# Reloading the attended rows in the attention drain instead of in the expert stage

## The chip, the cores and the metric

The kernel runs on one core of one Trainium2 chip. The metric is device microseconds of one launch: median of 3 runs 1348.06 us (1346.85 to 1348.44). PE is the matmul engine, PEld its weight loads, DVE the vector engine, ACT the scalar engine, POOL the GpSimd engine, SP the engine that issues most DMAs.

## The reference

The input is 128 x 128 token ids. Each token is embedded (three neighbouring table rows are added, width 128), normalised, and passed through a gated attention unit with squared ReLU; the sum is `h`. Then comes a transformer block on `layernorm(h)`, whose result is added to `h`:

```python
x = x + attn_out                      # x is layernorm(h): the "attended" rows
x2 = layernorm(x, ln2_g, ln2_b).reshape(B * S, H)
probs = softmax(x2 @ wr)              # 64 experts, top 2
...                                   # rows are put into 64 expert buffers, at most C = 1024 rows each
h_e = gelu(buf @ w1 + b1); y = h_e @ w2 + b2
return x + moe_out                    # and h + that
```

So the result is `h + attended + gated expert rows`. This text is about where `h + attended` is added up.

## The kernel before

`h` (`h_all`, 128 sequences of 128 x 128 f32) stays on chip for the whole run. The work has three stages in one program; every engine runs its own list, and semaphores order them.

**Front** (`embedding` and `front`): 32 groups of 4 sequences. The attention part is software pipelined: step `i` of 39 handles group `i` in its first layer and group `i-7` in its last. In step `i` DVE adds the attended rows of group `f = i-5` into `xa` (L1057), and SP stores them to DRAM (`attended`, L549) and, after every second group, zeroes 1 MB of the DRAM buffer `back` (L552). Steps 35 to 38 are the drain: no group is left in the first layers. There the routing of the last groups runs: logits, top 2 (L1031, L1035), `b_oh` (L1046), the ranks (POOL `b_ohs` L651, PE, DVE L1083 to L1102, which ends with the row addresses `b_sidx`), and POOL scatters the rows into `slots` with 8 indirect DMAs a step (L605). DVE ends the stage with the gate values (L1109 to L1120).

**Experts** (`experts_stage`): SP waits until every scatter has landed and the gates are done. Then for each of 64 experts it issues, in a ring of 4 buffers: the first 128 rows `x0` (L1215), the weights `w12` (L1219, 576 KB; those of experts 0 to 3 are loaded in the front), further rows `xl` if the expert has more than 128 (L1224), and `xs`, two sequences of attended rows (L1229, 128 KB). The weights of expert `e` are issued once `y0` of expert `e-4` is done. In step `i` PE does the first layer of expert `i-1` (`c_ph`, L1294), transposes `x0` of expert `i` (`c_px`, L1300), does the second layer of expert `i-2` (`c_py`, L1305), and then the further rows of expert `i-1` (L1256, L1268, L1277). DVE in step `i`: `xt0` (L1382), `d0` (L1384), the join `h += xs` of expert `i-1` (L1391), `y0` of expert `i-2` (L1394), the further rows (L1364, L1373). POOL scatters results into `back` (L1419). From expert 4 on, the steps stand in a hardware loop, four to a turn, for SP, PE, ACT and DVE.

**Combine** (`combine_stage`): loads `back`, scales by the gates and adds to `h`.

Of the kernel before, what the change touches and what calls it, by code (L numbers as in the profile page):

```python
# [14 lines left out]
F32 = mybir.dt.float32  # L15
# [3 lines left out]
ALU = mybir.AluOpType  # L19
# [3 lines left out]
P = 128  # L23
VOCAB = 8000
TAPS = 3
SEQS = 128
G = 4
GROUPS = SEQS // G
# [3 lines left out]
E = 64  # L32
# [17 lines left out]
def after(eng, sem, value):  # L50

    if not isinstance(value, int) or value > 0:
        eng.wait_ge(sem, value)


def settle(eng, s):


    eng.sem_inc(s.settled, 1)
# [43 lines left out]
def embedding(nc, s, ins, ctx, held):  # L103
# [51 lines left out]
    LOADS = 5  # L155
    LAG = 5
    CUT = 112
# [248 lines left out]
    stage.sync, stage.gpsimd, stage.tensor, stage.scalar, stage.vector = sync, gpsimd, tensor, scalar, vector  # L406
    stage.steps = GROUPS + LAG
    stage.h1_done, stage.zeroed, stage.r_done, stage.vb_done = h1_done, zeroed, r_done, vb_done
# [3 lines left out]
def in_turn_of(emb, steps, over):  # L412
    def in_turn(first, second):

        for i in range(emb.steps):
            first(i)
            if i >= emb.steps - over:
                second(i - emb.steps + over)
        for i in range(over, steps):
            second(i)  # L420
    return in_turn


def front(nc, s, ins, held):
    own_place = ExitStack()
    place = own_place

    def sb(name, shape, dt=F32):
        return place.enter_context(nc.sbuf_tensor("b_" + name, shape, dt))
# [4 lines left out]
    def sem(name):  # L434
        return held.enter_context(nc.semaphore("b_" + name))
# [9 lines left out]
    side = sb("side", [P, 4])  # L445
# [15 lines left out]
        emb = embedding(nc, s, ins, embed_place, held)  # L461
    s.b1 = held.enter_context(nc.sbuf_tensor("b1", [P, E * FC], F32, side="right"))
    s.warm = held.enter_context(nc.sbuf_tensor("warm", [P, 1], F32, side="right"))
    s.w12 = [held.enter_context(nc.sbuf_tensor(f"w12_{i}", [P, 2 * FF + P], F32, side="right")) for i in range(4)]
    with ExitStack() as place:
        zeros = sb("zeros", [P, BACK_PART])
# [42 lines left out]
        pv_ps, u_done, ta_ps, rd_done, att_done = (sem(x) for x in ("pv_ps", "u", "ta_ps", "rd", "att"))  # L509
        at_ps, at_done, wo_ps, xa_done = (sem(x) for x in ("at_ps", "at", "wo_ps", "xa"))  # L510
        kept_off = [sem(f"kept_off{i}") for i in range(4)]
        bn2_done, mv2_done = sem("bn2"), sem("mv2")
        n2_done, token_done, choice_done, x2_ps, x2_done, lg_ps, lg_done = (
            sem(x) for x in ("n2", "token", "choice", "x2_ps", "x2", "lg_ps", "lg"))
# [6 lines left out]
        LOADS = 5  # L521
        EARLY, MADE = 3, 14
        OVER = 4
        LAG = 7
        SCATTERS = 2 * G
        M_EVEN, M_ODD, ONE_EVEN, ONE_ODD = range(4)
# [3 lines left out]
        def pair_cols(r, half):  # L530
            return slice(r * 512 + half * 256, r * 512 + half * 256 + 256)
        in_turn = in_turn_of(emb, GROUPS + LAG, OVER)

        def sync(sp):
            first_loads, embed = emb.sync(sp)
            first_loads()
            for dst, src in ((wq, "wq"), (wk, "wk"), (wv, "wv"), (wo, "wo"), (wr, "wr")):
                sp.dma_start(dst[:], ins[src]).then_inc(loaded, 16)
            embed()

            sp.wait_ge(emb.h1_done, GROUPS)
            for e, (buf, done) in enumerate(zip(s.w12, s.w_loaded)):
                sp.dma_start(buf[:], ins["w12"][e:e + 1].rearrange("a p f -> p (a f)")).then_inc(done, 16)
            sp.wait_ge(loaded, 16 * LOADS)

            sp.wait_ge(zeros_made, 1)
            for f in range(GROUPS):
                sp.wait_ge(xa_done, f + 1)
                sp.dma_start(ins["attended"][:, f * G:(f + 1) * G, :], xa[f % 4][:]).then_inc(kept_off[f % 4], 16)  # L549
                if f % 2 == 1:  # L550
                    part = f // 2
                    sp.dma_start(ins["back_parts"][part * P:(part + 1) * P], zeros[:]).then_inc(zeroed, 16)  # L552
            for b in range(4):
                sp.wait_ge(kept_off[b], 16 * (GROUPS // 4))
            sp.wait_ge(zeroed, 16 * BACK_PARTS)
# [391 lines left out]
        def vector(dve):  # L947
            V = nc.vector
# [10 lines left out]
            def stats(src, bnb, mvb, bn_sem, mv_sem, k0):  # L959
# [4 lines left out]
                for t in range(G):  # L964
                    dve.wait_ge(bn_sem, G * k0 + t + 1)
                    settle(dve, s)
                    V.bn_aggr(mvb[:, t, :], bnb[:, t, :]).then_inc(mv_sem, 1)

            def body(i):
                ph = i % 4  # L970
                quad = i // 4

                def on(l):
                    return 0 <= i - l < GROUPS

                w, c = i - 3, (ph - 3) % 2
                x, d = i - 4, (ph - 4) % 2
                f = i - 5
# [10 lines left out]
                def lower(h):  # L989
                    pair = 2 * w + h  # L990
                    dve.wait_ge(mt_ps, pair + 1)
                    after(dve, st_ps, pair - 1)
                    V.tensor_tensor(qa[h][:].rearrange("p (s e) n -> p s e n", e=2),
                                    p_m[:].rearrange("p (s e n) -> p s e n", s=2, e=2),
                                    q[c][:, 2 * h * P:2 * h * P + 2 * P].rearrange("p (s e n) -> p s e n", s=2, e=1)
                                    .to_broadcast([P, 2, 2, P]), ALU.add).then_inc(qa_done, 1)
# [106 lines left out]
                                    ALU.add).then_inc(slot_done, 1)  # L1103
                if on(3):
                    lower(1)

            in_turn(embed, body)
            dve.wait_ge(cb_done, 2 * GROUPS)
# [11 lines left out]
            V.tensor_tensor(s.gates[:, :, 1], egap[:], kept[:, :, 1], ALU.mult).then_inc(gate_done, 1)  # L1120
            dve.wait_ge(gate_done, 6)
            dve.wait_ge(counted, 1)

        stage = Shared()
        stage.sync, stage.gpsimd, stage.tensor, stage.scalar, stage.vector = sync, gpsimd, tensor, scalar, vector
# [6 lines left out]
def experts_stage(nc, s, ins, held):  # L1132
# [3 lines left out]
    RING = 4  # L1136
    FIRST, TWO, FEW, MORE = 1, 2, 3, 4
    LATER = FEW + MORE
    PART = SEQS // E
    with ExitStack() as ctx:  # L1140
        def sb(name, shape, dt=F32):
            return ctx.enter_context(nc.sbuf_tensor("c_" + name, shape, dt))
# [1 line left out]
        def ring(name, shape, dt=F32):  # L1144
            return [sb(f"{name}{i}", shape, dt) for i in range(RING)]

        def sem(name):
            return held.enter_context(nc.semaphore("c_" + name))
# [8 lines left out]
        xt0, xtl = sb("xt0", [P, P]), sb("xtl", [P, LATER * P])  # L1157
        ht0 = [sb(f"ht0_{i}", [P, FC, P]) for i in range(2)]
        htl = sb("htl", [P, FC, LATER * P])
        xs = ring("xs", [P, PART, P])  # L1160
        y0, yl = sb("y0", [P, E, P]), ring("yl", [P, LATER, P])
        p_x, p_xl, p_y, p_yl = bank("px"), bank("pxl"), bank("py"), bank("pyl")
        p_h = [bank(f"ph{i}") for i in range(FC)]
# [1 line left out]
        x0_loaded, xl_loaded = ([sem(f"{x}_loaded{i}") for i in range(RING)] for x in ("x0", "xl"))  # L1165
        moved = [sem(f"moved{i}") for i in range(RING)]
        s.all_back = sem("all_back")
        sent0, joined = sem("sent0"), sem("joined")
        s.joined = joined
        xs_loaded = [sem(f"xs_loaded{i}") for i in range(RING)]  # L1170
        x0_ps, xt0_done, d0_done, h0_ps, ht0_done, y0_ps, y0_done = (
            sem(x) for x in ("x0_ps", "xt0", "d0", "h0_ps", "ht0", "y0_ps", "y0"))
        xl_ps, xtl_done, dl_done, hl_ps, htl_done, yl_ps, yl_done = (
# [38 lines left out]
        def sync(sp):  # L1212
            def body(e, quad, ph, on, count):
                after(sp, d0_done, e - RING + 1)
                sp.dma_start(x0[ph][:], ins["slots"][bass.ds(e * CAP, P)]).then_inc(x0_loaded[ph], 16)  # L1215

                after(sp, y0_done, e - RING + 1)
                if not isinstance(e, int):
                    sp.dma_start(w12[ph][:],  # L1219
                                 ins["w12"][bass.ds(e, 1)].rearrange("a p f -> p (a f)")).then_inc(s.w_loaded[ph], 16)  # L1220

                def load(units):
                    for first, n in units:
                        sp.dma_start(xl[ph][:, first:first + n, :],  # L1224
                                     ins["slots"][bass.ds(e * CAP + (FIRST + first) * P, n * P)].rearrange(
                                         "(p t) n -> p t n", t=n)).then_inc(xl_loaded[ph], 16)
                by_count(sp, count, load)
                after(sp, joined, e - RING + 1)
                sp.dma_start(xs[ph][:], ins["attended"][:, bass.ds(e * PART, PART), :]).then_inc(xs_loaded[ph], 16)  # L1229

            for done in s.scattered:
                sp.wait_ge(done, s.all_sent)
            sp.wait_ge(s.gate_done, 6)
            sp.wait_ge(s.counted, 1)
            experts(body, sp, 0, 0)
# [110 lines left out]
        def vector(dve):  # L1346
# [6 lines left out]
            def body(i, quad, ph, on, count):  # L1353
                e1, b1_ = i - 1, (ph - 1) % RING
# [25 lines left out]
                if on(0):  # L1380
# [3 lines left out]
                    nc.vector.scalar_tensor_tensor(d0[:, bass.ds(i, 1)], x0[ph][:, CHOICE:CHOICE + 1],  # L1384
                                                   s.experts[:, bass.ds(i, 1)], x0[ph][:, TOKEN:TOKEN + 1],
                                                   ALU.not_equal, ALU.add).then_inc(d0_done, 1)
                if on(1):
                    dve.wait_ge(xs_loaded[b1_], 16 * (quad + (ph - 1) // RING) + 16)
                    settle(dve, s)
                    hs = s.h[:, bass.ds(e1 * PART, PART), :]  # L1390
                    nc.vector.tensor_tensor(hs, xs[b1_][:], hs, ALU.add).then_inc(joined, 1)  # L1391
                if on(2):
                    dve.wait_ge(y0_ps, e2 + 1)
                    nc.vector.tensor_tensor(y0[:, bass.ds(e2, 1), :].rearrange("p a n -> p (a n)"), p_y[:, 0:P],  # L1394
# [3 lines left out]

            dve.wait_ge(s.counted, 1)
            experts(body, dve, 2, 1)  # L1400
            dve.wait_ge(joined, E)

        def gpsimd(pool):

# [47 lines left out]
def combine_stage(nc, s, ins, out, held):  # L1452

    BUFS = 4
    with ExitStack() as ctx:
# [3 lines left out]
        def sem(name):  # L1459
            return held.enter_context(nc.semaphore("d_" + name))  # L1460
# [17 lines left out]
        def sync(sp):  # L1478
            def body(i, quad, ph):
                after(sp, res_done, i - BUFS + 1)  # L1480
                sp.dma_start(got[ph][:], ins["back_tokens"][:, bass.ds(i * G, G)]).then_inc(got_in[ph], 16)
            sp.wait_ge(s.all_back, 1)
            sp.wait_ge(s.joined, E)
            groups(sp, body)

        def scalar(act):
# [113 lines left out]
```

## Time and profile before

| | |
|---|---|
| median of 3 runs | 1348.06 us |
| profiled execution | 1351.08 us, its span 1349.4 us |
| busy share of the span | PE 83%, DVE 68%, ACT 63%, POOL 60% |
| the chain that ended last | PE 67%, issue 9%, DVE 7%, ACT 6%, DMA 6% |
| front, drain, experts, combine | 0 to 835, 835 to 887, 887 to 1273, 1273 to 1349 us |

The span is the profiled time between first and last instruction; the other 1.7 us lie around it. The averages hide the stages: PE is busy almost throughout in the front and the expert stage, and nearly idle in the drain and in the combine stage.

### The profile page before, as it was taken

What the parts mean: (1) busy time and instruction counts of PE and PEld (TensorE: products, weight loads), DVE (VectorE), ACT (ScalarE), POOL (GpSimd) and SP (SyncE); (2) the same over time, 40 slices, a digit from 0 to 9 for tenths busy, and PEclk for the clock granted to TensorE, in tenths of its full rate; (3) what the DMA queues carried; (4) which work ended last, traced back from release to release, by engine and by line L of the source; (5) the groups of instructions that cost most, each with busy time, mean ns of one, the idle gap of its engine ahead of it and who ended that gap; (6) DMA issues with size and microseconds to landing.
All of it is one profiled execution on the core that took longest, in us unless ns stands there. A gap on an engine that the chain in (4) does not pass through costs nothing.

```text
span 1349.4 us, 36031 instructions
## 1 busy us (share of the span) xinstructions
PE 1123.9 (83%) x11153; PEld 915.9 (68%) x11154; DVE 917.2 (68%) x2786; ACT 850.1 (63%) x1803; POOL 807.1 (60%) x967
## 2 busy tenths in 40 slices
PE   1999999998799999999999997355998989899500
PEld 0688888886577777778787775245777878777400
DVE  2888988986579999999999987412233333233287
ACT  1777777775589998899989985212444343344365
POOL 6888888763215777777777776733354343443433
PEclk9999999999999999999999999568999999999855
DMA  8888888770111222212211111115445564536398
GB/s 244 269 261 275 243 265 273 242 234 1 71 49 71 83 83 73 72 64 78 86 57 57 60 66 56 49 52 166 164 159 199 173 206 150 182 127 216 132 361 317
DMA packets 126168, 202.03 MB, mean 150 GB/s; under 512 B 18717, under 2 KB 89920, under 8 KB 123952
## 3 DMA queue, kind: packets, MB, share of 16 engines
q1 hardware_dynamic: 101776, 151.27, 33.0%
q0 software_dynamic: 24224, 48.72, 11.8%
q8 instruction: 82, 1.34, 0.4%
q14 instruction: 86, 0.70, 0.2%
HBM read 100.11 MB, written 96.01 MB: 145 GB/s over the span
## 4 chain that ended last, share of the span: by engine, by line
PE 67%; issue 9%; DVE 7%; ACT 6%; DMA 6%; POOL 2%; SPq 1%; DVEq 1%; ACTq 0%; POOLq 0%
PE c_ph L1268 7%; PE b_s L684 5%; PE b_v L721 4%; PE b_s L699 4%; ACT b_et L852 4%; PE c_pyl L1277 4%; PE a_bank L272 4%; PE a_bank L247 4%; PE a_bank L280 4%; DMA d_got<-back 4%; PE c_ph L1294 4%; PE c_py L1277 2%; PE a_bank L253 2%; PE a_bank L254 2%; PE a_bank L265 2%
## 5 line engine op out<-in xcount | busy, mean ns | idle before, releaser
L605 POOL DMA_INDIRECT slots<-b_rows,b_sidx x256 | 257.2, 1005 | 90.7 <-issue 87.4
L1339 ACT ACTIVATE c_ht<-c_ph,b 128x128 f32<-128x128 f32 x256 | 73.2, 369 | 198.0 <-PE c_ph L1294 198.0
L1419 POOL DMA_INDIRECT back<-c_yl,c_dl x97 | 95.6, 985 | 156.7 <-DVE c_yl L1373 133.2
L216 POOL DMA_INDIRECT a_emb<-in_table,ids x128 | 145.6, 1138 | 37.7 <-issue 37.4
L985 DVE TENSOR_REDUCE b_mxp<-b_s 128x16 f32<-128x2048 f32 x64 | 146.4, 2288 | 26.4 <-PE b_s L684 24.0
L852 ACT ACTIVATE b_et<-b_s 128x2048 f32<-128x2048 f32 x64 | 120.0, 1875 | 28.4 <-PE b_s L699 28.4
L627 POOL TENSOR_TENSOR b_rs<-b_ve,expo 128x12 f32<-128x12 f32 (+2 forms) x37 | 76.1, 2055 | 74.4 <-DVE b_nm L1080 74.1
L1331 ACT ACTIVATE c_htl<-c_ph,b 128x384 f32<-128x384 f32 (+3 forms) x132 | 73.7, 575 | 56.4 <-PE c_ph L1268 54.2
L1419 POOL DMA_INDIRECT back<-c_y,c_d x64 | 62.6, 979 | 69.8 <-DVE c_y L1394 52.0
L1268 PE MATMUL c_ph<-c_xtl,w 128*128 128x384 f32 (+3 forms) x264 | 90.8, 495 | 13.8 <-DVE c_xtl L1364 13.8
L1294 PE MATMUL c_ph<-c_xt,w 128*128 128x128 f32 x512 | 76.9, 297 | 22.5 <-issue 20.3
L1382 DVE TENSOR_SCALAR c_xt<-c_px,vec 128x128 f32<-128x128 f32 x64 | 26.2, 410 | 91.1 <-PE c_px L1300 91.1
L1294 PEld LDWEIGHTS c_ph<-c_xt,w 128*128 128x128 f32 x512 | 68.7, 208 | 25.8 <-issue 23.4
L684 PE MATMUL b_s<-b_kp,b_q 32*128 32x256 f32 x1024 | 73.3, 399 | 10.1 <-ACT b_et L852 10.1
L1268 PEld LDWEIGHTS c_ph<-c_xtl,w 128*128 128x128 f32 x264 | 46.9, 193 | 50.3 <-DVE c_xtl L1364 18.9
L699 PE MATMUL b_s<-b_qa,b_kp 32*128 32x128 f32 x2048 | 75.1, 283 | 4.4 <-DVE b_mxp L985 4.3
L721 PE MATMUL b_v<-b_et,b_vone 128*32 128x128 f32 x2048 | 69.2, 276 | 5.3 <-DVE b_base L1087 4.4
L1373 DVE TENSOR_TENSOR c_yl<-c_py,w 128x384 f32<-128x384 f32 x12 | 6.7, 558 | 98.3 <-PE c_py L1277 98.3
L272 PEld LDWEIGHTS a_bank<-a_wo,a_vg 128*128 128x128 f32 x512 | 62.0, 192 | 16.4 <-issue 14.3
L1305 PE MATMUL c_py<-w,c_ht 128*128 128x128 f32 x512 | 72.1, 287 | 0.5 <-ACT c_ht L1339 0.5
L699 PEld LDWEIGHTS b_s<-b_qa,b_kp 32*128 32x128 f32 x2048 | 62.9, 186 | 10.9 <-DVE b_mxp L985 6.9
L721 PEld LDWEIGHTS b_v<-b_et,b_vone 128*32 128x32 f32 x2048 | 52.0, 109 | 22.8 <-issue 11.5
(172 smaller groups left out, 3110.1 us busy)
## 6 DMA issues: line engine op xcount, KB each, us to landing
w<-in_w SPq DMA_DIRECT2D x64, 576.0 KB
slots<-a_zrow SPq DMA_DIRECT2D x64, 528.0 KB
back<-b_zeros SPq DMA_DIRECT2D x16, 1024.0 KB
d_got<-back SPq DMA_DIRECT2D x32, 512.0 KB, 5.7
attended<-b_xa SPq DMA_DIRECT2D x32, 256.0 KB, 2.0
c_xs<-attended SPq DMA_DIRECT2D x64, 128.0 KB
out<-d_res POOLq DMA_DIRECT2D x32, 256.0 KB, 5.6
a_prev<-a_emb SPq DMA_DIRECT2D x32, 224.0 KB
```

The costliest lines, as they stand in the source:

```text
L216: nc.gpsimd.indirect_dma_start(emb[e % AHEAD][:, t, :], None, ins["table"], bass.IndirectOffsetOnAxis(ap=ids[:, e * G + t:e * G + t + 1], ...
L272: last = nc.tensor.matmul(b_o[:, t * P:(t + 1) * P], vg[:, ch, t * P:(t + 1) * P], wo[:, ch, :], start=(ch == 0), stop=(ch == 1))
L605: nc_g.indirect_dma_start(ins["slots"], bass.IndirectOffsetOnAxis(ap=sidx[:, 2 * (z * G + t) + kk:2 * (z * G + t) + kk + 1], axis=0), rows ...
L684: last = nc.tensor.matmul(p_s[:, pair_cols(r4, half)], q[c][lane4, t * P:(t + 1) * P], kp[c][lane4, :, t * P:(t + 1) * P], start=True, sto ...
L699: last = nc.tensor.matmul(p_s[:, at:at + P], kp[buf][lane4, eo, t * P:(t + 1) * P], qa[h][lane4, 2 * half + eo, :], start=True, stop=True)
L721: last = nc.tensor.matmul(p_v[32 * r4:32 * r4 + 32, k4 * P:(k4 + 1) * P], vone[d][:, 2 * h + half, 2 * r4 + eo, :], et[h][:, r4, k4, :], s ...
L852: nc.scalar.activation(et[h][:].rearrange("p a k n -> p (a k n)"), p_s[:], ACT.Exp).then_inc(ex_done, 1)
L985: V.tensor_reduce(mxp[:, 16:16 + 4 * P].rearrange("p (k r z) -> p r k z", k=4, z=32)[:, :, :, 0], p_s[:].rearrange("p (r k j) -> p r k j", ...
L1268: nc.tensor.matmul(p_h[ch][:, 0:n * P], w12[b1_][:, ch * P:(ch + 1) * P], xtl[:, first * P:(first + n) * P], start=True, stop=True).then_i ...
L1277: last = nc.tensor.matmul(yb[j][:, t * P:(t + 1) * P], htl[:, ch, (first + t) * P:(first + t + 1) * P], w12[b1_][:, FF + ch * P:FF + (ch + ...
L1294: last = nc.tensor.matmul(p_h[b1_ % 2][:, ch * P:(ch + 1) * P], w12[b1_][:, ch * P:(ch + 1) * P], xt0[:], start=True, stop=True)
L1419: nc.gpsimd.indirect_dma_start(ins["back"], bass.IndirectOffsetOnAxis(ap=index, axis=0), rows, None, bounds_check=2 * TOKENS - 1, oob_is_e ...
```

## The change

The joins leave the expert stage. The 64 loads of 128 KB and 64 adds of 128x256 become 16 loads of 512 KB and 16 adds of 128x1024, done in the front. A new pair of buffers `xs` (2 x 4 KB per partition) takes the place of the ring of four.

```diff
+    PIECE = 2
+    PIECES = s.pieces = GROUPS // PIECE
+    xs = [... "xs{i}", [P, PIECE * G, P], F32, side="right" ... for i in range(2)]
+        RELOADS = {27: (0, 1), 29: (2,), 30: (3,), 31: tuple(range(4, PIECES))}
+        JOINS = {34: (0,), 35: (1,), 36: (2, 3), 37: (4, 5)}
 def sync(sp):                                       # front
+            def reload(c):
+                for f in range(c * PIECE, (c + 1) * PIECE):
+                    sp.wait_ge(kept_off[f % 4], 16 * (f // 4 + 1))
+                after(sp, joined, c - 1)
+                sp.dma_start(xs[c % 2][:], ins["attended"][:, c*PIECE*G:(c+1)*PIECE*G, :]).then_inc(xs_loaded[c % 2], 16)
             for f in range(GROUPS):
                 sp.wait_ge(xa_done, f + 1)
...
+                for c in RELOADS.get(f, ()):
+                    reload(c)
 def vector(dve):                                    # front
+            def join(c):
+                dve.wait_ge(xs_loaded[c % 2], 16 * (c // 2 + 1))
+                hs = s.h[:, c * PIECE * G:(c + 1) * PIECE * G, :]
+                V.tensor_tensor(hs, xs[c % 2][:], hs, ALU.add).then_inc(joined, 1)
...                                                  # end of step i
+                for piece in JOINS.get(i, ()):
+                    join(piece)
...                                                  # after the gates
+            for piece in range(6, PIECES):
+                join(piece)
 def sync(sp):                                       # experts
-                after(sp, joined, e - RING + 1)
-                sp.dma_start(xs[ph][:], ins["attended"][:, bass.ds(e * PART, PART), :]).then_inc(xs_loaded[ph], 16)
 def vector(dve):                                    # experts
-                if on(1):
-                    dve.wait_ge(xs_loaded[b1_], 16 * (quad + (ph - 1) // RING) + 16)
-                    settle(dve, s)
-                    hs = s.h[:, bass.ds(e1 * PART, PART), :]
-                    nc.vector.tensor_tensor(hs, xs[b1_][:], hs, ALU.add).then_inc(joined, 1)
```

`after(sp, joined, c - 1)` means that the load of piece `c` waits for the join of piece `c-2`.

SP's list before, at the end of the front and the start of expert 0 (`back<-b_zeros` is the zeroing; L1183 reads the row count):

```order
L549 DMA attended<-b_xa 128x512 x2
L552 DMA back<-b_zeros 128x2048
L1183 TENSOR_LOAD number
L1215 DMA c_x<-slots 128x132
L1203 COMPARE_AND_BRANCH
```

The same place now; the loads of `xs` stand between the stores, and twelve of them behind the last:

```order
L558 DMA xs<-attended 128x1024 x2
L562 DMA attended<-b_xa 128x512 x2
L565 DMA back<-b_zeros 128x2048
L558 DMA xs<-attended 128x1024
L562 DMA attended<-b_xa 128x512
L558 DMA xs<-attended 128x1024
L562 DMA attended<-b_xa 128x512
L565 DMA back<-b_zeros 128x2048
L558 DMA xs<-attended 128x1024 x12
L1203 TENSOR_LOAD number
L1235 DMA c_x<-slots 128x132
L1223 COMPARE_AND_BRANCH
```

All sixteen loads now stand ahead of the first row load of expert 0 on SP's list.

DVE's list before, from the last gate values to the first step of the experts:

```order
L1117 TENSOR_TENSOR gates<-b_gsum,b_kept 128x128
L1118 TENSOR_TENSOR b_egap<-b_gsum,b_egap 128x128
L1120 TENSOR_TENSOR gates<-b_egap,b_kept 128x128
L1382 TENSOR_SCALAR c_xt<-c_px,vec 128x128
L1384 SCALAR_TENSOR_TENSOR c_d<-c_x,experts 128x1
```

The same place now:

```order
L1139 TENSOR_TENSOR gates<-b_gsum,b_kept 128x128
L1140 TENSOR_TENSOR b_egap<-b_gsum,b_egap 128x128
L1142 TENSOR_TENSOR gates<-b_egap,b_kept 128x128
L987 TENSOR_TENSOR h_all<-xs,h_all 128x1024 x10
L1400 TENSOR_SCALAR c_xt<-c_px,vec 128x128
L1402 SCALAR_TENSOR_TENSOR c_d<-c_x,experts 128x1
```

Ten of the sixteen joins stand between the gates and the first `xt0`; the other six stand at the ends of steps 34 to 37.

## Rows read from the trace of the kernel before

**Rows 1.** POOL's timeline in the drain: start us, us, engine, line, operation.

```profile
848.75 1.26 POOL L605 DMA_INDIRECT slots<-b_rows,b_sidx  x1 [0.30 <-issue]
...
867.90 0.68 POOL L651 TENSOR_TENSOR b_ohs<-b_oh 128x256 bf16<-128x256 bf16 x1
...
884.17 0.97 POOL L605 DMA_INDIRECT slots<-b_rows,b_sidx  x1 [0.30 <-issue]
```

**Rows 2.** DVE's timeline in the drain, idle before an instruction in brackets.

```profile
848.49 0.68 DVE L1090 TENSOR_TENSOR b_pm<-b_cb,b_oh 128x512 f32<-128x512 f32 x1
...
863.08 0.61 DVE L1031 MAX8 b_top<-b_lg 128x8 f32<-128x64 f32 x4 [1.79 <-ACT b_lg L879]
...
864.70 0.69 DVE L1046 TENSOR_TENSOR b_oh<-experts,b_ixf 128x512 bf16<-128x512 f32 x1
869.60 0.42 DVE L1083 TENSOR_TENSOR b_cb<-b_v,b_base 128x256 f32<-128x256 f32 x1 [4.21 <-PE b_v L800]
...
874.12 0.29 DVE L1120 TENSOR_TENSOR gates<-b_egap,b_kept 128x128 f32<-128x128 f32 x1
889.80 0.41 DVE L1382 TENSOR_SCALAR c_xt<-c_px,vec 128x128 f32<-128x128 f32 x1 [15.39 <-PE c_px L1300]
```

**Rows 3.** SP's DMA issues at the start of the experts.

```profile
887.09 0.35 SPq L1215 DMA_DIRECT2D c_x<-slots  x1
...
888.79 0.33 SPq L1229 DMA_DIRECT2D c_xs<-attended  x1
889.50 0.33 SPq L1215 DMA_DIRECT2D c_x<-slots  x1
```

**Rows 4.** PE's timeline at the start of the experts.

```profile
889.25 0.45 PE L1300 MATMUL c_px<-ident,c_x 128*128 128x128 f32 x1 [19.69 <-DMA c_x<-slots]
890.27 2.08 PE L1294 MATMUL c_ph<-c_xt,w 128*128 128x128 f32 x8 [0.58 <-DVE c_xt L1382]
893.36 0.48 PE L1300 MATMUL c_px<-ident,c_x 128*128 128x128 f32 x1 [1.02 <-DMA c_x<-slots]
```

**Rows 5.** Busy time by stretch; last three columns: PE's granted clock, DMA share, GB/s.

```profile
348.00:349.00 1.00, 1.00 (x14) 0.72 (x16) 0.42 (x1) 0.60 (x1) 0.00 (x0) 1.00 1.01 373
860.00:880.00 20.00, 2.90 (x13) 2.36 (x13) 8.04 (x34) 2.75 (x6) 15.55 (x17) 0.50 0.05 11
...
1040.00:1245.00 205.00, 183.38 (x1240) 157.66 (x1240) 65.89 (x200) 81.70 (x219) 87.41 (x90) 0.96 0.54 178
1084.00:1086.00 2.00, 0.00 (x0) 0.00 (x0) 0.29 (x1) 0.00 (x0) 1.66 (x2) 1.00 1.01 319
```

**Rows 6.** One 128x512 add with both inputs in SBUF, DVE's timeline.

```profile
1278.50 0.69 DVE L1507 TENSOR_TENSOR d_res<-d_part,d_second 128x512 f32<-128x512 f32 x1 [0.16 <-ACT d_second L1491]
```

**Rows 7.** Issue to landing of the 32 stores of 256 KB (L549).

```profile
DMA to landing us min/median/max: 2.0/2.0/3.5
```

**Rows 8.** Issue to landing of the 32 loads of 512 KB in the combine stage (`d_got`).

```profile
DMA to landing us min/median/max: 3.7/5.7/8.3
```

**Rows 9.** PE's first layer after a wait: the first and last of ten, and the longest.

```profile
930.11 1.13 PE L1294 MATMUL c_ph<-c_xt,w 128*128 128x128 f32 x8 [1.98 <-issue]
...
1086.14 1.61 PE L1294 MATMUL c_ph<-c_xt,w 128*128 128x128 f32 x8 [2.22 <-issue]
...
1215.11 1.13 PE L1294 MATMUL c_ph<-c_xt,w 128*128 128x128 f32 x8 [0.80 <-issue]
```

**Rows 10.** SP's issues in a run of experts with few rows.

```profile
1079.93 0.33 SPq L1219 DMA_DIRECT2D w<-in_w  x1
1080.63 0.33 SPq L1229 DMA_DIRECT2D c_xs<-attended  x1
1081.60 0.33 SPq L1215 DMA_DIRECT2D c_x<-slots  x1
1082.12 0.33 SPq L1219 DMA_DIRECT2D w<-in_w  x1
```

**Rows 11.** PE and DVE around one join of the expert stage.

```profile
963.97 1.06 PE L1305 MATMUL c_py<-w,c_ht 128*128 128x128 f32 x8
...
964.97 0.41 DVE L1391 TENSOR_TENSOR h_all<-c_xs,h_all 128x256 f32 x1
...
965.31 0.28 DVE L1394 TENSOR_TENSOR c_y<-c_py,w 128x128 f32 x1
965.54 0.68 DVE L1364 TENSOR_SCALAR c_xtl<-c_pxl,vec 128x384 f32<-128x384 f32 x1
```

More of the change, by code:

```diff
@@ L463, in front @@
     s.warm = held.enter_context(nc.sbuf_tensor("warm", [P, 1], F32, side="right"))
+    xs = [held.enter_context(nc.sbuf_tensor(f"xs{i}", [P, PIECE * G, P], F32, side="right")) for i in range(2)]
     s.w12 = [held.enter_context(nc.sbuf_tensor(f"w12_{i}", [P, 2 * FF + P], F32, side="right")) for i in range(4)]
@@ L511, in front @@
         kept_off = [sem(f"kept_off{i}") for i in range(4)]
+        xs_loaded = [sem(f"xs_loaded{i}") for i in range(2)]
+        joined = s.joined = sem("joined")
         bn2_done, mv2_done = sem("bn2"), sem("mv2")
@@ L546, in sync @@
             sp.wait_ge(zeros_made, 1)
+            def reload(c):
+                for f in range(c * PIECE, (c + 1) * PIECE):
+                    sp.wait_ge(kept_off[f % 4], 16 * (f // 4 + 1))
+                after(sp, joined, c - 1)
+                sp.dma_start(xs[c % 2][:], ins["attended"][:, c * PIECE * G:(c + 1) * PIECE * G, :]).then_inc(xs_loaded[c % 2], 16)
             for f in range(GROUPS):
@@ L1138, in experts_stage @@
     LATER = FEW + MORE
-    PART = SEQS // E
     with ExitStack() as ctx:
@@ L1159, in experts_stage @@
         htl = sb("htl", [P, FC, LATER * P])
-        xs = ring("xs", [P, PART, P])
         y0, yl = sb("y0", [P, E, P]), ring("yl", [P, LATER, P])
@@ L1167, in experts_stage @@
         s.all_back = sem("all_back")
-        sent0, joined = sem("sent0"), sem("joined")
-        s.joined = joined
-        xs_loaded = [sem(f"xs_loaded{i}") for i in range(RING)]
+        sent0 = sem("sent0")
         x0_ps, xt0_done, d0_done, h0_ps, ht0_done, y0_ps, y0_done = (
@@ L1400, in vector @@
             experts(body, dve, 2, 1)
-            dve.wait_ge(joined, E)
+            dve.wait_ge(s.joined, s.pieces)
         def gpsimd(pool):
@@ L1482, in sync @@
             sp.wait_ge(s.all_back, 1)
-            sp.wait_ge(s.joined, E)
+            sp.wait_ge(s.joined, s.pieces)
             groups(sp, body)
```

## The prediction

> **What bounds the kernel now.** I read the chain of waits first, then the busy time by stretch, then the timelines of POOL, DVE, SP and PE around the end of the front, and last the waits inside the expert stage. The chain runs through PE while groups or experts fill it, and through POOL in the drain: the scatters follow each other without a gap up to the one at 884.17 us [rows 1]. DVE has long been done: its last gate value ends at 874.12 + 0.29 = 874.41, and its next instruction is the first `xt0` at 889.80, 15.4 us later [rows 2]. SP issues the first row load at 887.09, after the last scatter has landed [rows 3]. So there is a hole of 12.7 us on SP and 15.4 us on DVE, with DMA at 11 GB/s [rows 5]. In the expert stage PE is 89% busy from 1040 to 1245 us at a mean granted clock of 0.96 [rows 5].
>
> **What is removed.** 64 loads of 128 KB, 64 adds of 0.41 us on DVE, and on SP the issues with their waits and address arithmetic. None of the three engines is the bound of the stage on its own, so I look for places where PE waits for them.
>
> *SP and DMA.* In runs of experts with no further rows SP takes 1082.12 - 1079.93 = 2.19 us per expert, of which 0.97 lie between the `xs` issue and the next row load [rows 10]; a PE step of such an expert is 0.9 + 0.1 + 0.9 us by the starts in the same runs, about 1.9. In the same place the DMA engines are full, 319 GB/s at a share of 1.01 [rows 5]. PE's first layer or its transposition waits ten times in the stage for rows or weights, leaving out the start and the two entries of the loop: three waits of 1.9 to 2.3 us, one of 1.4, six of 0.4 to 0.95, together 11.7 us [rows 9]. One `xs` less ahead of the awaited transfer gives 131 KB / 319 GB/s = 0.41 us and about 0.5 us of SP's 0.97, so 0.9 us per wait, or the whole wait where it is shorter: 7.8 us. Waits of one burst share their cause, so I take 6. Bounds: 0 and 11.7.
>
> *DVE.* The second layer of PE ends at 963.97 + 1.06 = 965.03; `y0` starts only at 965.31, behind the join that began at 964.97, and `xtl`, on which PE waits, starts behind `y0` at 965.54 [rows 11]. Without the join `xtl` could start some 0.1 us earlier; its transposes end at about 965.35 and cap it. This happens at the 21 experts with further rows: 2.1 us. I take 1.5. Bounds: 0 and 21 x 0.41 = 8.6.
>
> *Clock.* From 1040 to 1245 the mean granted clock is 0.96, and it is low behind the long waits: the eight matmuls at 1086.14 take 1.61 us, against 1.13 behind short ones [rows 5, 9]. At most 0.04 x 205 = 8.2 us are lost to it. If some long waits shrink, a part comes back: I take 1.5. Bounds: 0 and 8.2.
>
> Expert stage together: -9.0 us (0 to -28).
>
> **What is added.** Join `c` needs load `c`; load `c` needs join `c-2`; DVE reaches joins 6 to 15 only after the gates.
>
> *One join.* A 128x512 add of two SBUF tensors takes 0.69 us [rows 6], one of 128x256 0.41 [rows 11]; two more steps of 0.28 give 1.25 us for 128x1024.
>
> *One load.* The trace has no 512 KB load on an empty queue. The row load of 66 KB takes 889.25 - 887.09 = 2.16 us from issue to use [rows 3, 4]; 457 kB more at 373 GB/s [rows 5] is 1.2: L = 3.4 us. From below: a 256 KB store, 2.0 [rows 7]. From above: 512 KB beside three others, 5.7 [rows 8]. The queue is as good as empty here, so I stay at 3.4.
>
> *Joins 0 to 5.* Join 0 and 1 fall into idle time of DVE of about 1 us; joins 2 and 3 (2.5 us) push the top-2 step of step 37, joins 4 and 5 (861.3 to 863.8) that of step 38, which was idle until 863.08 for ACT, so it starts 0.7 late [rows 2]. `b_oh` then ends at 866.1, and POOL wants it for `b_ohs` at 867.90 [rows 1]: covered, with 1.8 us left. If that cover is gone, POOL's chain is late by the rest. The loads of 2 and 3 make SP wait behind joins 0 and 1, which ends before the stores that follow.
>
> *Joins 6 to 15.* Loads 6 and 7 are in by 868. Join 6 ends at 875.7, join 7 at 876.9. From there two buffers go round with a period of L + join + 0.1 = 4.75 us. Join 13 ends at 876.9 + 3 x 4.75 = 891.2, join 14 at 875.7 + 4 x 4.75 = 894.7, join 15 at 895.9. Queued behind on SP: load 15 waits for join 13, and the row load of expert 0 stands behind it, so it is issued at 891.7 instead of 887.09, and lands behind load 15 at about 894.7. Queued behind on DVE: `xt0`, now 895.9 instead of 889.80. PE's first layer follows 0.47 later and takes 2.08 [rows 4], to 898.5. The second `x0`, without an `xs` ahead (0.7 us of SP [rows 3]), is in by about 897.4, before that. So PE's second transposition moves from 893.36 to 898.5: +5.1 us. POOL's last scatter, late or not, is then hidden by the joins. Each us of L is worth 4 us: at L = 2.0 the cost is 0, at L = 5.7 it is about +14.
>
> *DVE against POOL.* One scatter began at 848.75 while a DVE multiply of two SBUF inputs ran (848.49 to 849.17), and took 1.26 us instead of 0.97 [rows 1, 2]. Joins are longer. I add 0.9 us for `b_ohs` and the gates coming late. The sum is +6.0 us (0 to +17).
>
> By the Trainium skill, "SBUF — State Buffer", section "Who interferes with whom", a DVE instruction with two SBUF inputs blocks a GpSimd instruction that reads SBUF until it ends. By that rule, the lengthened scatter is no accident.
>
> **Sum.** -9.0 + 6.0 = -3.0 us. Against the profiled execution: 1351.08 - 3.0 = 1348.1. That execution is 3.0 us above the median of the runs, so on their scale the forecast is 1348.06 - 3.0 = 1345.
>
> **The rivals.**
> - *The loads' round trip replaces the scatters as the bound of the drain, and the experts give little back.* It ends slower: +6 at 891 to 898 us, -2 in the experts (waits that come from 576 KB of weights being issued only after `y0` of four experts earlier, which the change leaves), so 1352. It decides from L above 2.5 us if the expert stage gives less than 3. For it: L = 3.4 is well read, the 9 us are not. Against: DMA at 1.01 of share where PE waits longest.
> - *The two cancel*: experts give 5 to 7, 1347 to 1349.
> - *The ring fits into the hole*: L about 2.3, cost +1, experts -9, so 1340. For it: nothing but the 2.0 us of the stores.
> - *POOL is held up by the joins.* Eleven joins (2 to 12) run while it scatters; if each holds it for half its length, 0.63 us, the last scatter lands 6.9 us late, at 893.6 instead of 886.7, the row load follows at 894 and the cost is +9: 1348. This is the skill's rule above at full weight; one multiply out of several in the trace shows an extension, and only by 0.3.
>
> **How the numbers follow.** Chances: forecast 0.40, slower rival 0.24, cancelling 0.20, the ring that fits 0.11, POOL held up 0.05. A measurement of this kernel can tell about 0.2%, 2.7 us, so "faster" begins at 1345.4. Of the forecast 0.33 lies there and 0.07 within, with the fitting ring 0.44 faster. Within 0.2%: 0.07, most of the cancelling case and of POOL's, 0.27. Slower: 0.29. The forecast's own range is 1341 to 1349; the one for 8 in 10 takes in the slower rival and most of the fitting ring: 1337 to 1354.
>
> **What the profile after would show.** Adds of 128x1024 of about 1.25 us; joins 8 to 15 in pairs every 4.75 us, with DVE waiting for `xs<-attended`; the first row load at about 891.7 and the first `xt0` at about 896; a first transposition of PE late by as much; then the stretch from the second transposition to the end of the last expert shorter by 9 us, with fewer waits ahead of the first layer and a clock above 0.96. I am wrong if the pair period is under 4 or over 5.5 us, if SP is free before 888, or if the waits of the first layer still add up to over 9 us.

## The result

The change makes the kernel slightly slower: 1349.51 us against 1347.70 (medians of 20 runs each), ratio of the two kernels 1.0023, 95% interval 1.0012 to 1.0034, which is +3.1 us. (The ratio is taken over all runs; the two medians by themselves are 1.8 us apart.) A second pass (e9 below, 12 runs) gave 1.0028 (1.0017 to 1.0039). The forecast was 3 us faster. The time lies in the stated range, on the side of the slower rival.

The profiled execution of the changed kernel has a span of 1348.8 us, less than the 1349.4 of the one before. One execution of each does not show a difference of 3 us; the runs do. What the profile shows is where time moved.

**The drain.** The chain of waits of the changed kernel, from the gates to the first row load of expert 0 (start us, us, what):

```profile
875.33 0.30 DVE gates L1142
...
875.66 2.37 DVE h_all L987 x2
...
878.10 4.74 DMA xs<-attended
...
882.87 1.23 DVE h_all L987
...
884.17 3.89 DMA xs<-attended
...
888.09 1.24 DVE h_all L987
...
889.40 4.58 DMA xs<-attended
...
894.00 1.23 DVE h_all L987
...
895.31 0.32 SPq L558
...
896.90 3.40 DMA c_x<-slots
```

Read it downwards: joins 6 and 7, then loads 9, 11 and 13 with their joins in turn, then load 15 on SP, then at last the row load. None of this was on the chain before, where POOL's scatters stood up to 884 us [rows 1]. Three round trips of a load (4.74, 3.89, 4.58 us) now bound the end of the front. In e9, a second execution of the same kernel, the same three loads on its chain are

```profile
878.90 4.77 DMA xs<-attended
...
885.00 3.42 DMA xs<-attended
...
889.75 3.46 DMA xs<-attended
```

The first trip is long in both; the other two differ by 0.5 and 1.1 us. The last two joins and the first `xt0` on DVE's timeline:

```profile
896.16 1.23 DVE L987 TENSOR_TENSOR h_all<-xs,h_all 128x1024 f32<-128x1024 f32 x1 [0.94 <-DMA xs<-attended]
898.89 1.23 DVE L987 TENSOR_TENSOR h_all<-xs,h_all 128x1024 f32<-128x1024 f32 x1 [1.50 <-DMA xs<-attended]
901.00 0.41 DVE L1400 TENSOR_SCALAR c_xt<-c_px,vec 128x128 f32<-128x128 f32 x1 [0.88 <-PE c_px L1318]
```

and PE's second transposition, with the matmuls ahead of it:

```profile
901.46 2.08 PE L1312 MATMUL c_ph<-c_xt,w 128*128 128x128 f32 x8 [0.58 <-DVE c_xt L1400]
903.33 0.42 PE L1318 MATMUL c_px<-ident,c_x 128*128 128x128 f32 x1
```

`xt0` moved from 889.80 to 901.00 [rows 2], the second transposition from 893.36 to 903.33, by 10.0 us [rows 4] (in e9 to 902.57, by 9.2). `xt0` waits 0.88 us for PE, not for join 15 (done at 900.12): here SP's late row load and DVE's joins end within a microsecond of each other.

**The expert stage.** Busy time from the second transposition to the start of the last `y0` (columns as in [rows 5]: length, then PE, PEld, DVE, ACT, POOL busy, clock, DMA share, GB/s), first before, then the changed kernel:

```profile
893.36:1269.15 375.79, 331.07 (x2216) 281.58 (x2216) 117.48 (x352) 146.00 (x385) 155.86 (x159) 0.96 0.50 163
```

```profile
903.33:1270.50 367.17, 324.77 (x2217) 275.39 (x2216) 95.88 (x289) 146.58 (x388) 154.54 (x159) 0.97 0.44 145
```

The stage is 8.6 us shorter in this pair. Of that, 6.3 us are PE's busy time: the same matmuls (2216 and 2217 on record) took 331.07 and 324.77 us. Idle time of PE fell by only 2.3 us, from 44.7 to 42.4. The ends of the stage are thus 1.35 us apart, and the combine stage, which takes 78.3 to 80.3 us in the profiled executions, was 1.9 us shorter.

### The profile page after: what moved, and what is told of

It reads as the page before. It is cut to its first block, busy times and chain, and to the rows that moved or that the text cites. A ratio compares the mean times of both kernels' runs of the same rounds, so it can differ in the third digit from the quotient of the medians.

```text
span 1348.8 us, 35677 instructions
## 1 busy us (share of the span) xinstructions
PE 1118.4 (83%) x11153; PEld 909.6 (67%) x11154; DVE 914.2 (68%) x2738; ACT 849.6 (63%) x1803; POOL 808.5 (60%) x967
## 3 DMA queue, kind: packets, MB, share of 16 engines
q8 instruction: 82, 1.34, 0.4%
## 4 chain that ended last, share of the span: by engine, by line
PE 66%; DMA 8%; issue 8%; DVE 8%; ACT 6%; POOL 2%; SPq 1%; DVEq 0%; ACTq 0%; POOLq 0%
PE c_ph L1286 6%; PE b_s L699 5%; PE b_v L736 5%; PE b_s L714 4%; ACT b_et L867 4%; PE a_bank L272 4%; PE c_pyl L1295 4%; PE a_bank L280 4%; PE c_ph L1312 4%; PE a_bank L247 3%; DMA d_got<-back 3%; PE c_py L1323 3%; PE c_py L1295 2%; PE a_bank L253 2%; PE a_bank L254 2%
## 5 line engine op out<-in xcount | busy, mean ns | idle before, releaser
L1286 PE MATMUL c_ph<-c_xtl,w 128*128 128x384 f32 (+3 forms) x264 | 89.1, 488 | 14.7 <-DVE c_xtl L1382 14.7
L699 PE MATMUL b_s<-b_kp,b_q 32*128 32x256 f32 x1024 | 73.7, 401 | 10.1 <-ACT b_et L867 10.1
L736 PEld LDWEIGHTS b_v<-b_et,b_vone 128*32 128x32 f32 x2048 | 52.5, 110 | 22.8 <-issue 11.7
```

The costliest lines, as they stand in the source:

```text
L699: last = nc.tensor.matmul(p_s[:, pair_cols(r4, half)], q[c][lane4, t * P:(t + 1) * P], kp[c][lane4, :, t * P:(t + 1) * P], start=True, sto ...
L736: last = nc.tensor.matmul(p_v[32 * r4:32 * r4 + 32, k4 * P:(k4 + 1) * P], vone[d][:, 2 * h + half, 2 * r4 + eo, :], et[h][:, r4, k4, :], s ...
L1286: nc.tensor.matmul(p_h[ch][:, 0:n * P], w12[b1_][:, ch * P:(ch + 1) * P], xtl[:, first * P:(first + n) * P], start=True, stop=True).then_i ...
```

## The experiments

All ratios are to the kernel before on the same chip.

### e1 and e12: four load buffers

```diff
+        halves = zeros[:].rearrange("p (b t n) -> p b t n", b=2, n=P)
+        spot = [xs[0][:], xs[1][:], halves[:, 0], halves[:, 1]]
+        place_of = [c % 2 if c < 4 else c % 4 for c in range(PIECES)]
-                after(sp, joined, c - 1)
+                earlier = [k for k in range(c) if place_of[k] == place_of[c]]
+                # wait for the join of earlier[-1]; with none, for the last zeros to be stored
```

> The changed kernel with four load buffers in the drain in place of two (the two new ones are the halves of the zero buffer, free once the last 1 MB of zeros is stored). Theory A (the loss is the round trip of the loads through two buffers: 10.0 us later at PE's second transposition, while the expert stage gives back 8.6): loads 8 to 11 are issued before or at the gates, joins 6 to 15 follow each other with at most 1.5 us of idle between them, the first row load is issued at 888 to 890 us instead of 896.9, the first xt0 lies at 891 to 893 instead of 901.0, and the whole is 6 to 8 us below the kernel before (ratio 0.994 to 0.996). Rival B (the joins hold up POOL's scatters, whatever the buffers): the last scatter starts at 889 or later, the row load at 892 or later, ratio 0.997 to 1.0. Rival C (the expert stage gains only because it starts later, the absolute end is set elsewhere): end unchanged, ratio 1.00.

Ratio 0.9978 (0.9964 to 0.9992): faster than before, by about 3 us; in the second pass 0.9980 (0.9964 to 0.9995), 0.0048 under the changed kernel measured beside it (e9). DVE, SP and PE in e1:

```profile
878.55 1.23 DVE L996 TENSOR_TENSOR h_all<-b_zeros,h_all 128x1024 f32<-128x1024 f32 x1 [0.31 <-DMA b_zeros<-attended]
880.64 1.23 DVE L996 TENSOR_TENSOR h_all<-b_zeros,h_all 128x1024 f32<-128x1024 f32 x1 [0.86 <-DMA b_zeros<-attended]
...
885.34 2.59 DVE L996 TENSOR_TENSOR h_all<-b_zeros,h_all 128x1024 f32<-128x1024 f32 x2
892.67 0.41 DVE L1409 TENSOR_SCALAR c_xt<-c_px,vec 128x128 f32<-128x128 f32 x1 [4.74 <-PE c_px L1327]
```

```profile
889.74 0.35 SPq L1244 DMA_DIRECT2D c_x<-slots  x1
```

```profile
895.00 0.42 PE L1327 MATMUL c_px<-ident,c_x 128*128 128x128 f32 x1
```

The idle times between joins are under 1 us (one of 1.5 in e12), the joins end at 887.9 and DVE then waits 4.7 us for the row load. So the round trip through two buffers was the bound, as theory A says. In e1 and e12 the chain of waits runs through POOL's scatters again. The start is still 1.6 us later than before (2.6 in e12), in spite of gates that were done 0.8 us earlier in this execution: POOL's last scatter starts at 886.35. From the last gate value to the last scatter it is 13.1 us in e1 and 11.4 in e12, against 10.1 before; single scatters beside joins take up to 1.97 us. So what rival B names is there, with a smaller effect. The gain over the kernel before is about half of what theory A named, because it took 8.6 us for the expert stage's gain (see e2, e11).

### e2 and e11: no loads of attended rows and no joins

```diff
-                for c in RELOADS.get(f, ()):
+                for c in ():
-                for piece in JOINS.get(i, ()):
+                for piece in ():
-            for piece in range(6, PIECES):
-                join(piece)
```

(Also left out: the waits for the joins at the end of the expert stage and in the combine stage.)

> The changed kernel with all loads of the attended rows and all joins left out (the result lacks the attended rows), so what is left is the gain of the expert stage alone. Theory A: the first row load stays at 887 us, the stretch from PE's second transposition to the last y0 is 8 to 10 us shorter than before (375.8 us before, 367.2 in the changed kernel), ratio 0.993 to 0.9945. Rival C (the gain belongs to the late start): the stretch is as long as before, ratio 1.00.

Ratios 0.9969 (0.9955 to 0.9984) and 0.9967 (0.9953 to 0.9981): -4.2 and -4.4 us, not -8.6. The first row load is issued at 887.61, so the start is as before, and the stage's gain does not need a late start: rival C falls. But the gain is half of what the pair of profiles showed. The stretch from the second transposition to the last `y0` took 367.45 us in e2 and 370.33 in e11.

### e3 and e10: the drain part alone

```diff
+                after(sp, joined, start + e - RING + 1)
+                sp.dma_start(xs[ph][:], ins["attended"][:, bass.ds(e * PART, PART), :]).then_inc(xs_loaded[ph], 16)
+                    nc.vector.tensor_tensor(hs, xs[b1_][:], hs, ALU.add).then_inc(joined, 1)
```

(the lines of the expert stage of before, put back into the changed kernel)

> The drain part alone: the front of the changed kernel with its 16 loads and joins, and the expert stage of the kernel before with its 64 loads and joins (the attended rows are added twice in the result). Theory A: the start of the experts is as late as in the changed kernel (PE's second transposition 10 to 11 us later than before) and nothing is given back: +9 to +11 us, ratio 1.007 to 1.008. Rival C: the late start is absorbed in the expert stage, which then takes 6 us or more less than 375.8; ratio under 1.003.

Ratios 1.0083 (1.0067 to 1.0098) and 1.0071 (1.0051 to 1.0090): +11.2 and +9.6 us. PE's second transposition stood at 902.02 and 900.40, 8.7 and 7.0 us later than in the profile before. The cost of the drain is handed on whole; that it measures 2.5 us more than these two shifts is at the edge of the intervals (from +9.0 and +6.9 us up).

The stretch took 369.10 and 371.51 us, 6.7 and 4.3 less than in the profile before, with the same loads and joins. Rival C had named 6 us or more for this length, but its ratio, under 1.003, did not come. Both profiled executions were the fastest of their runs (1351.61 and 1351.79 us, medians 1355.95 and 1354.25), and e7, which starts on time and keeps its loads, has 369.87. A length from one profile is thus no measure of a few microseconds.

### e4: the reloads on ACT's queue

```diff
-                for c in RELOADS.get(f, ()):
-                    reload(c)                     # SP
+                for c in {32: (0, 1), 35: (2,), 36: (3,), 37: (4, 5), 38: (6, 7)}.get(i, ()):
+                    reload(c)                     # ACT, after step i
+            for c in range(8, PIECES):
+                reload(c)
```

> The changed kernel with the 16 reloads issued from ACT's queue instead of SP's, in the same order and with the same two buffers. SP is then free when the last scatter has landed. Theory A1 (SP's row load standing behind load 15 is what delays the experts): the first row load is issued at 889 to 890 us, but xt0 on DVE still waits for join 15 at about 900; PE's second transposition moves from 903.3 to about 902; gain 1 to 2 us over the changed kernel, ratio to before about 1.001. Theory A2 (only SP's place in the queue counts): PE's second transposition at 896, ratio 0.997.

Ratio 1.0049 (1.0031 to 1.0067, 4 runs); the changed kernel had 1.0023 (1.0012 to 1.0034), not measured side by side, so e4 is no faster and perhaps slower. SP issued the first row load at 892.55, 4.4 us earlier than in the changed kernel, and it did not help: the last join started at 901.00 and `xt0` at 902.14. SP's place in the queue alone is not it (A2 falls); DVE waits for join 15 all the same. A1's gain of 1 to 2 us did not come either: the last join lay 2.1 us later. Why the loads took longer from ACT's queue was not tested.

### e5: joins that read PSUM

```diff
+                if c < 2:
                     V.tensor_tensor(hs, xs[c % 2][:], hs, ALU.add).then_inc(joined, 1)
+                else:
+                    V.tensor_tensor(hs, p_s[:, 0:PIECE * G * P]..., hs, ALU.add).then_inc(joined, 1)
```

> The changed kernel, but joins 2 to 15 add a PSUM tile (old scores) in place of the loaded rows; the loads, the waits and the size of the add stay (the result is not the sum). So DVE has one SBUF input instead of two in 14 of 16 joins. Theory P (a DVE add of two SBUF inputs holds up a scatter that starts beside it): no scatter from 850 us on takes over 1.1 us because of a join (before this: 1.29, 1.48, 1.81 in the changed kernel, mean 1.05 over 29 against 0.99 over 28 in the kernel before), and the last one starts 1.5 to 2 us earlier than 886.5. Rival Q (the DMA writes of the reloads hold the scatters up): the long scatters stay. Both: the joins' pair period is unchanged at about 5.1 us, since it is the loads' round trip.

One execution, so only its profile is read, not its time. POOL's scatters from 850 to 890 us (busy us, mean ns of one), first in the changed kernel, then in e5:

```profile
L620 POOL DMA_INDIRECT slots<-b_rows,b_sidx x26 | 27.5, 1058 | 8.1 <-issue 7.8 <-DVE b_oh L1066 0.3
```

```profile
L620 POOL DMA_INDIRECT slots<-b_rows,b_sidx x26 | 26.0, 1001 | 8.1 <-issue 8.1
```

And single ones, in the changed kernel, where joins began at 882.87 and ran to 884.10:

```profile
876.44 1.29 POOL L620 DMA_INDIRECT slots<-b_rows,b_sidx  x1 [0.30 <-issue]
...
883.11 1.81 POOL L620 DMA_INDIRECT slots<-b_rows,b_sidx  x1 [0.30 <-issue]
```

in e5, beside joins at 876.21 and 883.08:

```profile
867.10 1.26 POOL L620 DMA_INDIRECT slots<-b_rows,b_sidx  x1 [0.30 <-issue]
...
877.00 0.98 POOL L620 DMA_INDIRECT slots<-b_rows,b_sidx  x1 [0.30 <-issue]
...
883.39 0.97 POOL L620 DMA_INDIRECT slots<-b_rows,b_sidx  x1 [0.30 <-issue]
```

Theory P holds: with one SBUF input no scatter beside a join is long. The two long ones left stand beside other operations with two SBUF inputs: one at 850.23 (1.23 us) beside the multiply `b_pm` (849.94 to 850.62), one at 867.10 beside the comparison `b_oh` (866.83 to 867.52). The DMA writes of the reloads were the same, so rival Q falls. From the last gate value to the last scatter it is 10.1 us in e5, as before the change, and 11.2 in the changed kernel. It does not matter there: the row load was issued at 897.17 in e5 too, and the joins waited for loads as before.

### e6 and e7: loads or adds alone

```diff
-                after(sp, joined, e - RING + 1)                      # e6
-                sp.dma_start(xs[ph][:], ins["attended"]...)          # e6
-                    dve.wait_ge(xs_loaded[b1_], ...)                 # e6
-                    nc.vector.tensor_tensor(hs, xs[b1_][:], hs, ALU.add).then_inc(joined, 1)
+                    nc.vector.tensor_tensor(hs, hs, hs, ALU.add).then_inc(joined, 1)   # e6
+                    dve.sem_inc(joined, 1)                           # e7 (loads kept)
```

> The kernel before with the 64 loads of attended rows and their waits left out; the 64 adds of 128x256 stay and add h to itself (the result is not the sum). This is the SP and DMA part of what the expert stage gained. Leaving out loads and adds gave -4.2 us (ratio 0.9969). Theory D (it is all traffic and SP time): 0.9955 to 0.9975. Theory V (the adds on DVE matter as much): 0.9980 to 0.9995.

> The kernel before with the 64 adds left out; the 64 loads, the wait for each and the count after it stay (the result lacks the attended rows). Theory D: 0.9995 to 1.0005. Theory V: 0.9975 to 0.9990. The prediction's term was 1.5 us of 1348, 0.9989.

e6: 0.9966 (0.9950 to 0.9983), -4.6 us, as much as leaving out both. e7: 0.9989 (0.9971 to 1.0006), -1.5 us with an interval that holds no change as well as the 1.5 us of the forecast: it can't tell the theories apart by time. The traces say that the adds did not hold up `xtl`: PE's waits for it add up to 13.8 us in the kernel before and 14.7 in the changed one (14.8 in e8, 14.1 in e7).

```profile
PE c_ph L1268 <- DVE c_xtl L1364: 13.8, 19, 1.1
```

```profile
PE c_ph L1286 <- DVE c_xtl L1382: 14.7, 20, 1.1
```

The busy times of the stretch, e6 first, then e7:

```profile
892.06:1260.34 368.28, 323.21 (x2216) 273.54 (x2216) 116.83 (x353) 146.78 (x388) 156.05 (x159) 0.98 0.44 145
```

```profile
893.94:1263.81 369.87, 325.30 (x2216) 274.64 (x2216) 95.88 (x289) 146.19 (x387) 154.35 (x159) 0.98 0.50 166
```

PE is idle for 45.1 us in e6 and 44.6 in e7, in the range of the profiles with loads and adds (44.0 to 47.5), and above all without either (41.9 to 44.4). So the runs show that the loads with SP's work for them are enough for the whole gain (theory D). Through which wait of PE it comes is not shown, and a share of the adds of up to 3.9 us (the end of e7's interval) is not excluded.

### e8: the kernel before once more

> The kernel before once more, to see how far two profiled executions of one kernel differ in the expert stage, and what a difference of nothing looks like. Theory S (the profiled execution of before was a slow draw of the expert stage, 375.8 us from PE's second transposition to the last y0): here the stretch takes 370 to 374 us, and the ratio is 0.9985 to 1.0015. Theory T (375.8 is its usual length, and the gain of 8.6 is real): 375 to 377 us.

Ratio 1.0003 (0.9987 to 1.0019). Its stretch took 374.75 us:

```profile
893.58:1268.33 374.75, 327.24 (x2217) 277.56 (x2216) 117.51 (x353) 146.91 (x388) 155.85 (x159) 0.97 0.50 164
```

Neither theory as stated: long, but divided otherwise, with 327.24 us of PE busy and 47.5 idle. The stretch from 1040 to 1245 us, in which I had read a clock of 0.96 [rows 5], has in e8, and then in the changed kernel:

```profile
1040.00:1245.00 205.00, 180.53 (x1278) 154.14 (x1276) 68.97 (x211) 84.23 (x228) 90.77 (x93) 1.00 0.55 180
```

```profile
1040.00:1245.00 205.00, 184.06 (x1309) 157.71 (x1309) 56.30 (x170) 83.09 (x224) 90.33 (x93) 1.00 0.47 156
```

So another execution of the kernel before, with the same joins, had a mean granted clock of 1.00 there. Both profiled executions of this kernel (1351.08 and 1349.44 us) were slower than the medians of 1347.7 and 1346.47 beside them.

### e9: the changed kernel beside its parts

> The changed kernel again, on one chip with the next three, so that the parts can be added up. Theory A (the parts add): its ratio minus 1 is that of e10 (drain part alone) plus that of e11 (all loads and joins left out), within the intervals: with e10 at 1.0075 and e11 at 0.9960 it is 1.0035. Rival C (part of the late start is absorbed, or the parts interact): the sum of e10 and e11 lies over 0.003 above it, as in the first pass (1.0083 and 0.9969 against 1.0023).

> The drain part alone, again: the changed kernel's front, the expert stage of the kernel before with its own 64 loads and joins (the attended rows are added twice). Theory A: 1.0065 to 1.0080, 8.7 to 10 us by the shift of PE's second transposition. Rival C: 1.0050 or less.

> All loads of the attended rows and all joins left out, again (the result lacks the attended rows). Theory A: 0.9950 to 0.9970. If the expert stage really gives 8.6 us, as the two profiled executions have it, 0.9935.

> The changed kernel with four load buffers, again. Theory A: 0.0045 to 0.0065 under e9 in ratio, 0.9975 to 0.9985 to the kernel before; it lies above e11 by what the joins still cost through POOL's scatters, 0 to 0.002.

e9: 1.0028 (1.0017 to 1.0039). The parts add to 0.0071 - 0.0033 = 0.0038, within the intervals. In the first pass they added to 0.0083 - 0.0031 = 0.0052 against 0.0023; those were not measured side by side, e3 has 4 runs, and the difference of 0.0029 is slightly more than the intervals allow (about 0.0024). The second pass, measured side by side, is the better one: the drain costs about 10 us, the experts give back 4 to 5.

## Why the prediction was wrong

**The bound before, and the ring: right.** The hole on SP and DVE, the loads that go round in two buffers, SP's row load stuck behind load 15 and DVE's `xt0` behind join 15 came as described, and so did the place of joins 0 to 5. A join took 1.22 us (forecast 1.25). The pair period of joins 8 to 15 was 4.9 to 5.9 us, mean 5.3 (4.8 in e9), forecast 4.75. From join 7 to join 9 it was 6.1 in both. In the forecast join 15 was to end last, ahead of the rows; in the profile the rows came 0.9 us behind it.

**The cost of the drain, +6.0 forecast: mis-sized, it is +9.6 to +11.2** (e10, e3). The term was L = 3.4 us, one load on an empty queue. The first of a pair took 3.6 to 4.1 us from issue to join: join 8 started at 880.63 on a load issued at 876.97, 3.7 us. But the second of a pair, which sets SP's path, took 4.74, 3.89 and 4.58 us, 1.0 us more than L on average. Three such trips make 3.0 us. In e9 they were 4.77, 3.42 and 3.46, together 1.45 us above the forecast. The steady part is load 9, issued 1.1 us behind load 8: 4.4 to 4.8 us in the five profiles with this ring on SP (changed, e9, e3, e10, e5). That two loads so close slow each other is the likely reason, not one that a run isolates; I had priced a load by itself and let two of them overlap at no price. The next 1.2 us at SP: between the end of join 13 (895.24) and the row load (896.90) lie 1.66 us, of which I had counted 0.5; it is 1.67 in e9. The chain shows what it is: the issue of load 15, the branches for it, and a read of the row count (L1203, 0.49 us). The row load itself took 3.40 us, forecast 3.0. DVE against POOL was +0.9 in the sum; the gates came 1.2 us later than before, 2.0 in e9.

**The gain of the expert stage, -9.0 forecast: mis-sized, it is -4.4** (e2, e11: 0.9969, 0.9967). By term:
- *Waits for rows and weights, -6 forecast.* In the changed kernel twelve such waits add up to 9.7 us, where ten made 11.7 [rows 9]; over 9 was one of my signs for wrong. The sum moves more than that between executions of one kernel: fourteen waits make 14.5 in e8, the kernel before. Over the profiles PE's idle time in the stretch was 44.7, 47.5, 44.0 and 46.5 us with the loads and the adds (before, e8, e3, e10), and 42.4, 43.7, 42.0, 44.4, 42.2, 42.0, 41.9 and 42.4 without (changed, e9, e2, e11, e1, e12, e4, e5): 45.7 against 42.6, so -3.1, half of the forecast. With the loads alone or the adds alone it was 44.6 (e7) and 45.1 (e6). I gave every wait a whole 0.9 us; which waits kept theirs, and why, stays open.
- *DVE, -1.5 forecast: 0 by the trace.* The heavy expert that I read [rows 11] looks like this afterwards, PE's second layer first:

```profile
971.23 1.06 PE L1323 MATMUL c_py<-w,c_ht 128*128 128x128 f32 x8
...
972.03 0.21 DVE L1402 SCALAR_TENSOR_TENSOR c_d<-c_x,experts 128x1 f32 x1
972.45 0.29 DVE L1407 TENSOR_TENSOR c_y<-c_py,w 128x128 f32 x1 [0.20 <-PE c_py L1323]
972.80 0.68 DVE L1382 TENSOR_SCALAR c_xtl<-c_pxl,vec 128x384 f32<-128x384 f32 x1
```

  `y0` now waits idle for PE where the join had stood. It starts 1.22 us behind the start of PE's second layer, 1.34 before, so the join had held it up by 0.12 us; most of the gap of 0.28 us behind PE's modelled end, which I put down to the join, is there without it (0.16). `xtl` starts 1.57 us behind the same point in both. PE's wait was 0.48 before and 0.49 after. By time e7 can't say: -1.5 us, from -3.9 to +0.8.
- *Clock, -1.5 forecast.* PE's busy time for the same matmuls was 331.1, 327.2, 325.1 and 325.0 us with the loads and the adds, 323.0 to 326.9 in the eight executions without. The means differ by 2.3 us, but one execution, the profile before, makes more than half of it. I had read the clock of 0.96 from 1040 to 1245 us from that one [rows 5]; e8, the same kernel, has 1.00 there. My rows bear out only in part that the long waits cost the clock: behind a wait of 1.98 us the eight matmuls took 1.13 us, and behind one of 2.22 us 1.61 [rows 9].

**The sum.** 6.0 - 9.0 had become about +9.6 - 4.4 = +5.2, measured +3.8 beside them (e9), and +3.1 in the first pass. The mechanism is that of the first rival, which named the ring as the bound and little given back; its numbers, +6 and -2, were both too small, and that their sum of +4 came near is luck. What remains open: 1.4 us between the parts and the whole in the second pass, inside the intervals, and 3.9 in the first, slightly outside.

**The other rivals.** The two did not cancel: the experts gave 4.4 us, not 5 to 7, and the drain cost more than 6. The ring did not fit into the hole (L was never 2.3). POOL's scatters were held up by adds of two SBUF inputs, as e5 shows. But not by 6.9 us: the last one started at 886.50, 2.3 us later than before, hidden by the joins. Only with four buffers does it set the start. (The rival's +9 did not follow from its own terms either, which move the row load by 6.9 us.) The Trainium skill, "SBUF — State Buffer", section "Who interferes with whom", says that a DVE instruction with two SBUF inputs contends with a GpSimd instruction that reads SBUF. The same section has it that `tensor_tensor` did not stall a DMA issued by GpSimd, and infers that generating its descriptors needs only the write side. For the indirect DMAs here the measurement decides: up to 1.81 us beside an add of two SBUF inputs, 0.97 with one (e5).

## What to carry to other kernels

Work put into a hole must fit the hole with its round trips, not with its busy time: here 12 us of adds stood in a hole of 15, but going round with loads through two buffers they needed 24. Price a ring from the time of a load with its neighbours in flight, and ask how many buffers make it vanish; buffers that are already dead at that point (here the zeros) cost nothing. And before a gain is worked out from waits and clock of one profile, ask how far that execution lies above the median: here it lay 3 us above, as much as the whole effect.

## What the runs showed of the hardware

- A VectorE add of 128x1024 with two SBUF inputs held up an indirect DMA issue of GpSimd that started during it: 1.29, 1.48 and 1.81 us instead of 0.97. The lengthening is 0.1 to 0.2 us less than what was left of the add. One issue that started only 0.02 us behind its add (850.95 in the changed kernel) took 0.97. With one input of the add in PSUM all of them took 0.97 to 0.98 (e5).
- Two loads of 512 KB, issued 1.1 us apart on one queue that carried little else (loads 8 and 9), took 3.4 to 3.7 us for the first and 4.4 to 4.8 for the second in five profiles. Loads issued 2 to 3 us apart took 3.2 to 4.6, without a clear order.
- The time of one set of 2216 matmuls differed by 3.8 us between two executions of one kernel (331.07 and 327.24, at mean granted clocks of 0.96 and 0.97), and by 8 us over all variants (323.2 in e6, at 0.98).
